# Token weights spread to 128 partitions straight from SBUF, one transfer for each expert

**Trace summary.** One profiled execution on the slowest core, in us unless ns is written; L12 is line 12 of the kernel. 1 busy time (PEld: TensorE's weight loads), 2 busy tenths in 40 slices (PEclk: granted clock), 3 DMA queues, 4 the chain that ended last, 5 costly groups with the idle time before them and its releaser, 6 DMA issues.

```text
span 271.4 us, 5127 instructions; the slowest of 8 cores (267.8 to 271.4 us)
## 1 busy us (share of the span) xinstructions
PE 253.1 (93%) x1697; PEld 150.6 (55%) x1697; DVE 238.3 (88%) x631; ACT 198.6 (73%) x353; POOL 63.2 (23%) x102
## 2 busy tenths in 40 slices
PE   6899999989999999889987988999899989999995
PEld 3565665555555555546822545456465656666552
DVE  1589988988999999889999899899778999999875
ACT  1168888881689899988899399969575767686652
POOL 7300001605000000014756664610151030101000
PEclk9999999999999999999999999999999999999999
DMA  6999999600000000000000000615335707072480
GB/s 155 293 324 315 333 319 340 159 4 0 1 0 2 0 1 2 1 0 2 0 2 0 2 1 2 179 61 128 113 91 183 266 2 271 2 266 89 183 297 31
DMA packets 11930, 30.00 MB, mean 111 GB/s; under 512 B 2200, under 2 KB 5504, under 8 KB 11904
## 3 DMA queue, kind: packets, MB, share of 16 engines
q1 hardware_dynamic: 11904, 29.69, 34.2%
HBM read 27.98 MB, written 1.71 MB: 109 GB/s over the span
## 4 chain that ended last, share of the span: by engine, by line
PE 63%; DMA 12%; ACT 9%; DVE 8%; issue 6%; SPq 0%; POOL 0%; DVEq 0%; ACTq 0%
PE psX L1709 8%; DMA arena<-token_weights 8%; PE psW L1496 8%; PE psX L1496 7%; PE psA L1496 7%; PE psF L1496 6%; ACT arena L947 3%; DMA arena<-in_x_dram 3%; PE psF L1595 2%; PE psA L1631 2%; PE psA L1456 2%; PE psW L1456 2%; DMA token_weights<-arena 2%; ACT arena L879 2%; PE psX L1684 1%
## 5 line engine op out<-in xcount | busy, mean ns | idle before, releaser
L1431 DVE TENSOR_TENSOR arena<-arena 128x392 f32<-128x392 f32 x64 | 34.0, 560 | 5.7 <-DMA arena<-token_weights 2.5
L1709 PE MATMUL psX<-arena,w2f 128*128 128x392 f32 x92 | 37.3, 499 | 0.5 <-DVE arena L1431 0.5
L947 ACT ACTIVATE arena<-arena,bh 128x1568 f32<-128x1568 f32 x16 | 24.6, 1599 | 1.2 <-DVE arena L559 1.2
L1496 PE MATMUL psA<-arena 128*128 128x392 f16 (+2 forms) x144 | 24.7, 325 | 0.3 <-DVE arena L1100 0.2
L1496 PE MATMUL psX<-arena 128*128 128x392 f16 (+2 forms) x144 | 24.8, 325 | 0.0
L1496 PE MATMUL psW<-arena 128*128 128x392 f16 (+2 forms) x144 | 24.7, 325 | 0.1
L1496 PE MATMUL psF<-arena 128*128 128x392 f16 (+2 forms) x144 | 24.7, 325 | 0.0
L841 ACT ACTIVATE arena<-arena 128x1568 bf16<-128x1568 int16 (+2 forms) x17 | 22.3, 1312 | 0.4 <-DVE arena L1065 0.2
L795 POOL TENSOR_TENSOR arena<-arena,neg_half 98x4 f32<-98x4 f32 x8 | 8.9, 1106 | 57.9 <-DVE arena L1369 57.9
L1017 ACT ACTIVATE arena<-psX,rwT 128x392 f32<-128x392 f32 x32 | 18.7, 583 | 4.0 <-PE psX L1686 2.8
L879 ACT ACTIVATE arena<-arena 128x784 bf16<-128x784 f32 x25 | 21.2, 847 | 0.1
(11 more groups left out here) (283 smaller groups left out, 623.1 us busy)
## 6 DMA issues: line engine op xcount, KB each, us to landing
arena<-in_x_dram SPq DMA_DIRECT2D x16, 784.0 KB, 17.7
arena<-token_weights SPq DMA_DIRECT2D x16, 784.0 KB, 6.8
out_dram<-arena SPq DMA_DIRECT2D x7, 196.0 KB, 7.5
arena<-in_L_conv_w_dram SPq DMA_DIRECT2D x2, 576.0 KB, 11.7
w1f<-in_L_ffn_w_dram SPq DMA_DIRECT2D x1, 512.0 KB, 12.7
w2f<-in_L_ffn_w_dram SPq DMA_DIRECT2D x1, 512.0 KB, 11.4
out_dram<-arena SPq DMA_DIRECT2D x2, 98.0 KB, 1.9
token_weights<-arena SPq DMA_DIRECT2D x8, 12.2 KB
```

What stands on the lines that cost most here:

```text
L947: a_.activation(v, v, ACT.Tanh, bias=bh4[:, 0:1]).then_inc(s_tanh, 1)
L1431: v_.tensor_tensor(weighed[:, v % WEIGHED_RING, :], hidden[:, v % HIDDEN_RING, :], spread[:, b % SPREAD_RING, j * HALF:(j + 1) * HALF], AL ...
L1496: ins = mm(rows_of(dst[:, b, 0:HALF])[:, r0 - b * ROWS:r1 - b * ROWS, c0:c1], cw[:, c, k * P:(k + 1) * P], signs[:, r0 + down:r1 + down, c ...
L1709: mm(acc[:, 0:HALF], w2f[:, j, :], weighed[:, v % WEIGHED_RING, :], start=False, stop=(j == EXPERTS - 1)).then_inc(s_down, 1)
```

**Timings so far.**

- time, median of 3 runs: 274.87 us
- time of the profiled execution: 273.19 us
- its span, slowest core: 271.4 us
- spans of the 8 cores: 267.8 to 271.4 us
- TensorE busy: 253.1 us (93%)
- VectorE busy: 238.3 us (88%)
- ScalarE busy: 198.6 us (73%)
- GpSimd busy: 63.2 us (23%)
- DMA moved: 30.00 MB, 11904 packets on the kernel's own queue
- granted TensorE clock: 1.000 on the slowest core

**Computes.**

```python
logits = tokens @ router_w.T
probs = softmax(logits)
rw, re = top_k(probs, 2)
rw = rw / max(rw.sum(-1), 1e-12)
combine = zeros((N, 8)).at[arange(N)[:, None], re].set(rw)
out = tokens
for e in range(8):
    h = gelu(tokens @ w1[e] + b1[e])
    y = h @ w2[e] + b2[e]
    out = out + combine[:, e:e + 1] * y
```

**Change tried.** For each group, every expert's row of `cT` goes from its one partition to all 128 partitions of `spread` by a transfer of its own (196 KB written). The store to DRAM, its semaphore and the reading back are gone. VectorE waits for each expert's transfer by itself (`PIECES` is 8), and ScalarE overwrites a slot of `cT` when all eight multiplies of the group that used it are done.

```diff
-PIECES = 2
+PIECES = 8
...
-        weights_d = nc.dram_tensor("token_weights", [CHAINS, EXPERTS, HALF], F32, kind="Internal").ap()
...
-        s_put = sem("token_weights_stored")
...
             def spread_weights(n):
 
                 sp.wait_ge(s_cT, n + 1)
-                sp.dma_start(weights_d[n], cT[:, n % 2, :]).then_inc(s_put, 16)
-                sp.wait_ge(s_put, 16 * (n + 1))
                 if n >= SPREAD_RING:
                     sp.wait_ge(s_weighed, EXPERTS * (n - SPREAD_RING + 1))
-                for k in range(PIECES):
-                    e0, e1 = EXPERTS // PIECES * k, EXPERTS // PIECES * (k + 1)
-                    sp.dma_start(spread[:, n % SPREAD_RING, HALF * e0:HALF * e1], weights_d[n, e0:e1].rearrange("e t -> (e t)")
-                                 .unsqueeze(0).to_broadcast([P, HALF * (e1 - e0)])).then_inc(s_spread[k][n % SPREAD_RING], 16)
+                for e in range(EXPERTS):
+                    sp.dma_start(spread[:, n % SPREAD_RING, HALF * e:HALF * (e + 1)],
+                                 cT[e:e + 1, n % 2, :].unsqueeze(1).to_broadcast([1, P, HALF])).then_inc(s_spread[e][n % SPREAD_RING], 16)
...
                     if n > 1:
-                        act.wait_ge(s_put, 16 * (n - 1))
+                        act.wait_ge(s_weighed, EXPERTS * (n - 1))
                     a_.activation(cT[:, n % 2, :], first_bank(n)[0:EXPERTS, 0:HALF], ACT.Copy).then_inc(s_cT, 1)
```

**Effect.** The kernel now needs 132.6% more time.

The changed kernel takes 637.09 us (median of 4 runs, 635.99 to 637.84) against 274.27 us (272.91 to 275.26, 4 runs) before: 2.326 times as long, 95% interval 2.317 to 2.335. The spans of the eight cores are 632.1 to 634.2 us, so every core suffers alike. In some runs the cores of one die ran at a lower granted clock and took longer (one of the 13 runs of the kernel before in the experiments took 294.85 us, and one of the two runs that copy from all partitions 313.91 us), and comparisons go by the other runs.

What follows compares the result with a forecast made beforehand. TensorE was taken to bound the kernel before; after the change, 64 transfers of 7.4 us (472 us) from 168.6 us end at 641, giving a span of about 645 and, with 3.5 more, 649 us, range 290 to 720.

Steps and rivals of the forecast that it cites:

- What bounds the kernel before: Where the change acts: TensorE, busy 93% of the span; VectorE's multiply waits for the spread transfers only 2.5 us in all.
- the gain of about 2.5 us at most: Removing the store, about 1.4 us a group, and starting expert 0 earlier gains at most VectorE's wait, about 2.5 us.
- the later groups slack after the second: Store and reading back are on the chain of waits in the first two token groups; later groups have slack.
- The rate of one partition: Spread transfers from SBUF: a sixteenth of the peak slice's 436 GB/s, 27 GB/s, so 196 KB take 7.4 us.
- one partition's share: A spread transfer reading one partition 128 times gets only that partition's part of the peak rate, 27 GB/s.
- The sum: Whole kernel: start 168.6 us, 64 transfers 472 us, 4.6 us after the last multiply, 3.5 us over the span: 649 us.
- the queue never runs empty: Queue of spread transfers: a group's weights come every 12 us, its transfers take 59 us, so work is always queued.
- The rival: Spread reads at DRAM speed: a group takes 6 to 9 us, hidden behind TensorE; 273 us; no separate chance given.

**Why the prediction was right.**

The cause of the 2.33-fold time is the source of the spread transfers. Each reads one SBUF partition 128 times, and a group of four neighbouring partitions gives only about 26 GB/s, so 196 KB take 7.7 us and 64 of them set the end. Four numbers show it. With the same 64 transfers reading from DRAM the kernel took 275.17 us; with transfers of the same size reading all 128 SBUF partitions once it took 271.11 us; with all of them reading partitions 0 to 3 it took 675.02 us; and with the changed kernel's own transfers, only in an order that alternates between partitions 0 to 3 and 4 to 7, 467.71 us.

- What bounds the kernel before: TensorE, with VectorE waiting only 2.5 us for the weights. This held. With the spread from all 128 partitions the store was gone and VectorE waited for no transfer, and yet that run was only 2.8 us below the 273.91 us of the kernel before beside it. That agrees with the gain of about 2.5 us at most that was forecast for losing the store and starting earlier. It is one run, with numbers that were not the weights. The changed kernel keeps nothing of it. One reading was off: the prediction gave the later groups slack after the second, but in the kernel before the third group's reading back, 6.45 us, is on the chain of waits too, and the 2.5 us are one short wait in each of the first three groups (1.06, 0.61 and 0.84 us). It moves nothing in the sum.
- The rate of one partition: no row showed it, and the prediction took a sixteenth of the peak slice of 436 GB/s, 27 GB/s and 7.4 us a transfer. Measured are 26.0 GB/s and 7.73 us when all transfers read one group of four partitions. The changed kernel has 28.0 GB/s and 7.16 us, since two groups overlap where the queue passes from one to the other. The prediction had said "one partition's share"; the share belongs to the group of four, as the reordering showed: 467.71 us instead of 637.09 with the same partitions read in another order. That 27 GB/s came near the mean pace is partly luck: the measured share is lower, 26.0, and the overlap that brings the pace to 28.0 was not foreseen.
- That share is also what the Trainium skill, "SBUF — State Buffer", section "Door 1: The DMA port swizzle (why `[64,N]` ≈ `[32,N]`)", gives: 27.6 GB/s over partitions 0 to 3, which share a port, while 4 to 7 are on another. The traces agree: 26.0 GB/s with partitions 0 to 3 alone, and in the changed kernel steps of 5.93 and 3.17 us, instead of about 7.7, where the reads change from one of these groups to the other.
- The sum: a start at 168.6 us, 472 us for 64 transfers of 7.4 us (7.37 unrounded) and 4.6 us from the last multiply to the end, 645 us of span, and 3.5 us more for the time, 649 us. Measured are 634.2 and 637.09. The 64 transfers took 461.0 us from the first issue (167.9) to the start of the last multiply (628.9) instead of 472. Two things are mis-sized in opposite ways: the first multiply starts 10.1 us after the first issue, not 7.37, and the other 63 steps are 7.16 us instead of 7.37, some 14 us less in all. What follows the last multiply takes 5.3 us instead of 4.6. The 3.5 us on top were taken from a median time and the span of another run; in each profiled run the time is 1.8 us over the span, both before (273.19 and 271.4) and after (635.99 and 634.2).
- That the queue never runs empty: from 167.9 us on it was served without a break, as the issues of 7.8 us in the chain of waits show; the weights of a group were always there first, and what the queue waited for before a group's transfers took 0.02 us.
- The rival, sixteen engines reading one partition as fast as they read DRAM, had 273 us. Its time is about what the kernel takes when the source is DRAM (275.17 us) or all 128 partitions (271.11 us). Its premise is refuted by the trace after: 31 GB/s in the mean from 200 to 600 us, where the kernel before moved up to 436 in a slice.

**What to carry to other kernels.**

A broadcast by DMA is paid at its source as well as at its destination: one row of SBUF read 128 times moves at about 26 GB/s here, while with the same rows read from DRAM VectorE waited 0.7 us in all, so a store of 1.4 us and a reading back can be the fast way. Where a chain of waits names a DMA issue that takes microseconds, ask first what the transfers ahead of it are held by: here it was 7.5 us in the median, and 0.4 us for the same transfers from DRAM. If such reads can't be avoided, order them so that neighbours in the queue read different groups of partitions (467.71 instead of 637.09 us here), and before trusting a removed store, look at what its wait was worth: VectorE waited 2.5 us in all.

**What the hardware showed that was not expected.**

- Spreading the sources over four groups of partitions instead of two brought only 4.34 instead of 4.49 us a transfer; some other limit takes over near 45 GB/s. About three transfers are under way in both cases, from different groups in the second, and yet less than two groups' share of 26 GB/s is moved. What the limit is was not tested.
- The pace changes a little within a run: steps of 7.8 us at first, of 7.5 us from 238 us on, and 7.8 again later, with the same source and size. No cause was looked for.
- TensorE's granted clock fell with its work. From 208 to 235 us it had been granted 1.00, the 2.4 GHz level, with 25.96 of 27 us busy; after the change it was 0.56 of full speed, a mean of the two levels that lies close to 1.2 GHz, with 11.37 of 27 us busy. The two rows (before, then after; us, then busy us and instructions of TensorE, weight load, VectorE, ScalarE and GpSimd, granted clock, DMA share, GB/s):

```profile
208.00:235.00 27.00, 25.96 (x173) 17.23 (x174) 25.15 (x79) 17.70 (x41) 3.84 (x4) 1.00 0.39 137
```

```profile
208.00:235.00 27.00, 11.37 (x40) 5.65 (x40) 6.78 (x24) 5.33 (x8) 0.00 (x0) 0.56 0.77 31
```

The matmuls of line 1704 (the second matrix) took 780 ns instead of 499 in the mean, which is 25 of the 67.5 us by which TensorE's busy time grew (320.6 instead of 253.1 us). It follows the stall and does not cause it: the clock was still granted 1.00 from 168 to 175 us, when the issues began to be held, and 0.66 from 175 to 182 us, when TensorE had come down to 4.32 of 7 us busy:

```profile
168.00:175.00 7.00, 6.34 (x54) 2.95 (x55) 6.47 (x9) 7.00 (x10) 4.37 (x3) 1.00 0.65 23
175.00:182.00 7.00, 4.32 (x23) 1.78 (x25) 2.96 (x19) 2.19 (x3) 0.00 (x0) 0.66 0.75 29
```
